# Routing weights applied to the hidden layer, experts summed in PSUM, in a graph layer with a mixture of experts

### What does this kernel compute?

```python
xn = _layernorm(x)
x = x + _L0_gnn_ref(xn, ...) + _L0_mix_ref(xn[None], ...)[0]
t = _layernorm(x)
probs = softmax(t @ router_w.T)
rw, re = top_k(probs, 2);  rw = rw / max(rw.sum(-1), 1e-12)
combine = zeros((N, 8)).at[arange(N)[:, None], re].set(rw)
out = t
for e in range(8):
    h = gelu(t @ w1[e] + b1[e], approximate=False)
    y = h @ w2[e] + b2[e]
    out = out + combine[:, e:e + 1] * y
x = x + out
```

### Which lines change?

The 128 x 8 weights of a batch are split in f16 parts, turned on TensorE into `cT` (24 rows), and spread by a matmul with `sel` over all partitions for one expert (`routing_wide`). VectorE multiplies the gelu output by that (`scaled`), and the f16 copy and the difference are taken of the product. The down products of the eight experts of a batch stay in two PSUM banks; b2 goes in with the weights at e == 0; one add per half batch brings them into `acc`. `acc` is one buffer, filled later, and `hT` is two. A slot now takes three turns, with the copy and the split in the second. ScalarE makes the copy (`hidden_hi`) after the Sign copy `one_hot_turned` and the small Exp behind it.

```diff
-        DOWN_AT = {t + 1: k for t, k in UP_AT.items()}
-        ADD_AT = {t + 2: k for t, k in UP_AT.items()}
+        SCALE_AT = {t + 1: k for t, k in UP_AT.items()}
+        DOWN_AT = {t + 2: k for t, k in UP_AT.items()}
+        ADD_AT = {t + 3: b for t, (b, e) in UP_AT.items() if e == X - 1}
...
+        def near_norm(s):
+            return s in FIRST or s + 1 in FIRST or s + 2 in FIRST
...
# ScalarE
                 if s in UP_AT:
                     hidden(*UP_AT[s])
-                    hidden_hi(*UP_AT[s])
+                if s - 1 in FIRST:
+                    routing_sb(FIRST[s - 1])
                 if s + 2 < NS:
                     one_hot_turned(s + 2)
                     if s in UP_AT:
                         act.activation(ready[:, s:s + 1], epsc[:, :], ACT.Exp)
+                if s in SCALE_AT:
+                    hidden_hi(*SCALE_AT[s])
...
+                if s + 2 in ADD_AT:
+                    unscaled(ADD_AT[s + 2], 0)
+                if s + 1 in ADD_AT and len(halves(ADD_AT[s + 1])) > 1:
+                    unscaled(ADD_AT[s + 1], 1)
...
# TensorE
+            def routing_turned(b, u):
+                pe.wait_ge(m_parts, b + 1)
...
+                pe.matmul(bank[2][:, 0:n], sel[:, e, :], cT[:, 0:n], start=True, stop=True).then_inc(m_wide, 1)
...
                 for c in range(n):
-                    of = bank[Y_BANK[i % 2]][:, c * D:(c + 1) * D]
-                    pe.matmul(of, onesq[:, :], b2p[:, e * D:(e + 1) * D], start=True, stop=False)
+                    of = bank[Y_BANK[h]][:, c * D:(c + 1) * D]
+                    if e == 0:
+                        pe.matmul(of, cT[:, (j + c) * P:(j + c + 1) * P], b2s, start=(c == 0), stop=False,
+                                  skip_group_check=True)
...
                 if s in UP_AT:
                     up(*UP_AT[s])
+                if s in SCALE_AT and not near_norm(s) and s - 1 not in FIRST:
+                    routing_wide(*SCALE_AT[s], s)
                 if s + 2 < NS:
                     turn(s + 2)
+                if s in SCALE_AT and near_norm(s):
+                    routing_wide(*SCALE_AT[s], s)
+                if s - 1 in FIRST:
+                    routing_turned(FIRST[s - 1], s)
...
+                if s - 1 in FIRST:
+                    routing_wide(*SCALE_AT[s], s)
                 if s in DOWN_AT:
                     down(*DOWN_AT[s], 0)
...
# VectorE
+            def scaled(b, e):
+                k, n = slot(b, e), of_batch[b] * P
+                dve.wait_ge(m_g, 2 * k + 2)
+                dve.wait_ge(m_wide, k + 1)
+                h_ = hT[k % 2][:, :, 0:n]
+                dve.tensor_tensor(h_, h_, bank[2][:, 0:n].rearrange("p (a n) -> p a n", a=1).to_broadcast([P, 2, n]),
+                                  ALU.mult).then_inc(m_scaled, 1)
...
-                for c in range(n):
-                    a_ = acc[b % 2][:, j + c, :]
-                    ins = dve.scalar_tensor_tensor(a_, bank[Y_BANK[i % 2]][:, c * D:(c + 1) * D], comb[:, b % 2, j + c, e:e + 1],
-                                                   a_, ALU.mult, ALU.add)
-                ins.then_inc(m_add, 1)
+                dve.tensor_tensor(acc[:, j:j + n, :], acc[:, j:j + n, :],
+                                  bank[Y_BANK[h]][:, 0:n * D].rearrange("p (j c) -> p j c", j=n), ALU.add
+                                  ).then_inc(m_add, 1)
...
                     values(s + 2)
+                if s - 1 in FIRST:
+                    combine(FIRST[s - 1])
+                if s in SCALE_AT and not near_norm(s) and s - 1 not in FIRST:
+                    scaled(*SCALE_AT[s])
                 if 0 <= s < NS:
                     for g in range(GS * s, GS * s + GS // 2):
                         add_up(g)
...
+                if s in SCALE_AT and near_norm(s):
+                    scaled(*SCALE_AT[s])
                 if s + 2 < NS:
                     shifts(s + 2)
-                if s in ADD_AT and len(halves(ADD_AT[s][0])) > 1:
-                    add(*ADD_AT[s], 1)
+                if s - 1 in FIRST:
+                    scaled(*SCALE_AT[s])
...
-                if s in UP_AT:
-                    split(*UP_AT[s])
+                if s in SCALE_AT:
+                    split(*SCALE_AT[s])
```

More of the change, by code:

```diff
@@ L114, in graph_layer @@
         free = 2 * WE
-        b2p = big[:, free:free + X * D // 2].bitcast(F16)
-        free += X * D // 2
+        XK = 3 * X
+        b2s = big[0:XK, free:free + D // 2].bitcast(F16)
+        free += D // 2
         PE_ = 2
         PIECES = X // PE_
-        hT = big[:, free:free + 2 * NB * P].rearrange("p (f n) -> p f n", f=2)
-        hTp = [big[:, free + (n + 1) * 2 * NB * P:free + (n + 2) * 2 * NB * P].bitcast(F16).rearrange(
+        hT = [big[:, free + n * 2 * NB * P:free + (n + 1) * 2 * NB * P].rearrange("p (f n) -> p f n", f=2) for n in range(2)]
+        hTp = [big[:, free + (n + 2) * 2 * NB * P:free + (n + 3) * 2 * NB * P].bitcast(F16).rearrange(
             "p (b f n) -> p b f n", b=2, f=2) for n in range(2)]
-        assert free + 6 * NB * P <= 2 * W * P
+        assert free + 8 * NB * P <= 2 * W * P
         stages = [big[:, free + n * PE_ * 2 * D:free + (n + 1) * PE_ * 2 * D].rearrange("p (e h f) -> p e h f", e=PE_, h=2)
                   for n in range(2)]
-        stageb = big[0:33, free:free + X * D]
+        stageb = big[0:XK, free:free + D]
         free += 4 * PE_ * D
@@ L128, in graph_layer @@
                   for n in range(2)]
-        assert X * D <= 4 * PE_ * D and free + 4 * (D + 1) <= 2 * W * P
+        assert free + 4 * (D + 1) <= 2 * W * P
         wraw = big[:, 0:8 * D].rearrange("p (n c) -> p n c", n=8)
@@ L345, in graph_layer @@
         place[0] = extra
-        acc = [part(NB, D) for _ in range(2)]
+        acc = part(NB, D)
+        sel = part(X * P // 2).bitcast(F16)[0:XK].rearrange("p (e f) -> p e f", e=X)
+        cT = part(NB * P // 2).bitcast(F16)[0:XK]
+        chl = part(NB * XK // 2).bitcast(F16).rearrange("p (j k) -> p j k", j=NB)
         fdp = sb("fdp", [P, 2, ST], F16)
@@ L372, in graph_layer @@
         CR = 2 * CW
[L374 removed]
+        loaded = {n: sem("loaded_" + n) for n in ("edges", "neighbours", "raw", "weights", "experts0", "experts1", "b2", "list")}
         filled, padded = sem("filled"), sem("padded")
@@ L388, in graph_layer @@
         std_done, rstd_done = sem("std_done"), sem("rstd_done")
-        (n_xn, n_xt, n_xnT, n_wh, n_fd, n_hi, n_less, n_lo, n_bias, n_sum, n_mean, n_var, n_ones) = (
-            sem("n_" + k) for k in ("xn", "xt", "xnT", "wh", "fd", "hi", "less", "lo", "bias", "sum", "mean", "var",
+        (n_xn, n_xt, n_xnT, n_wh, n_fd, n_less, n_lo, n_bias, n_sum, n_mean, n_var, n_ones) = (
+            sem("n_" + k) for k in ("xn", "xt", "xnT", "wh", "fd", "less", "lo", "bias", "sum", "mean", "var",
                                     "ones"))
@@ L411, in graph_layer @@
         w_hi, w_lo, b_parts = sem("w_hi"), sem("w_lo"), sem("b_parts")
[L412 to L415, removed]
+        m_st, m_ag, m_sd, m_rs, m_x2, m_acc, m_xt, m_xhi, m_xlo, m_lg, m_lcopy, m_diff, m_ex = (
+            sem("m_" + k) for k in ("st", "ag", "sd", "rs", "x2", "acc", "xt", "xhi", "xlo", "lg", "lcopy", "diff", "ex"))
+        m_up, m_g, m_hi, m_lo, m_y, m_add = (sem("m_" + k) for k in ("up", "g", "hi", "lo", "y", "add"))
+        m_parts, m_parts_ps, m_parts_T, m_wide, m_scaled = (
+            sem("m_" + k) for k in ("parts", "parts_ps", "parts_T", "wide", "scaled"))
         m_out = [sem(f"m_out{i}") for i in range(2)]
@@ L473, in graph_layer, with halves_before, scaled_before @@
         Y_BANK = (7, 1)
+        def halves_before(b):
+            return sum(len(halves(k)) for k in range(b))
+        def near_norm(s):
+            return s in FIRST or s + 1 in FIRST or s + 2 in FIRST
+        def scaled_before(s):
+            return sum(t < s for t in SCALE_AT)
         def scored(u):
@@ L598, in _ @@
                     sp.wait_ge(w_lo, 2 * PIECES)
-                    for n in (0, 32):
-                        sp.dma_start(stageb[n:n + 1, :], b2.rearrange("(a e) d -> a (e d)", a=1)
-                                     ).then_inc(loaded["b2"], 16)
+                    for n in range(3):
+                        sp.dma_start(stageb[n * X:(n + 1) * X, :], b2).then_inc(loaded["b2"], 16)
                 if s + 1 in A_AT:
@@ L747, in node_row @@
                     act.activation(tabh[q][:, D + 1:D + 2], valid[:, 0:1], ACT.Copy, scale=0.0)
-                act.copy(tabh[q][:, 0:D], of[:, 0:D]).then_inc(n_hi, 1)
+                act.copy(tabh[q][:, 0:D], of[:, 0:D])
                 act.activation(tab[q][:, D + 1:D + 2], of[:, D:D + 1], ACT.Copy, scale=valid[:, i:i + 1])
@@ L869, in norms, with unscaled, routing_sb @@
                     x_w = xs[:, ds(w, 1), :].rearrange("p a c -> p (a c)")
[L870 to L873, removed]
+                    act.activation(x2[:, j, :], x_w, ACT.Identity, bias=rsb[:, b % 2, 2, j:j + 1],
```

(71 more changed lines are left out.)

57 lines of the change are left out of this document (32 added, 25 removed).

### Where does the old version spend its time?

The page is one execution under the profiler, slowest core; times in us unless marked ns, Lnnn a source line. Parts: engine busy times, 40 slices in busy tenths (PEclk is TensorE's granted clock), DMA queues, the critical chain, the costliest instruction groups (busy, mean ns, idle before and its releaser), DMA issues.

```text
span 1981.9 us, 39862 instructions
## 1 busy us (share of the span) xinstructions
PE 1625.4 (82%) x13588; PEld 1238.9 (63%) x13588; DVE 1638.5 (83%) x3780; ACT 977.5 (49%) x2300; POOL 1030.3 (52%) x988
## 2 busy tenths in 40 slices
PE   3688888576996788888678888888897978899998
PEld 2566676465774576766546666666565656666666
DVE  5989898964778788887989999999999999976665
ACT  5431322132333333323357676767676667755565
POOL 3000000745777776776777777777777767700000
PEclk9798989797999799989889999999999999999999
DMA  6021211124765554443333434343433336930000
GB/s 194 7 76 42 73 50 57 45 87 125 197 182 139 147 147 123 119 111 98 103 103 98 110 94 106 93 106 95 103 93 102 93 100 87 89 37 11 12 12 14
DMA packets 121457, 182.19 MB, mean 92 GB/s; under 512 B 21490, under 2 KB 91902, under 8 KB 121214
## 3 DMA queue, kind: packets, MB, share of 16 engines
q0 software_dynamic: 45312, 120.06, 26.3%
q1 hardware_dynamic: 75904, 59.25, 9.5%
HBM read 152.43 MB, written 26.63 MB: 90 GB/s over the span
## 4 chain that ended last, share of the span: by engine, by line
DVE 49%; PE 27%; issue 13%; ACT 3%; DVEq 3%; DMA 2%; POOL 2%; SPq 1%; ACTq 0%; POOLq 0%
DVE mloc L1666 6%; PE banks L1283 5%; PE banks L1299 4%; DVE scr L1688 4%; DVE work L1860 4%; DVE big L1847 3%; PE banks L1027 3%; DVE big L1575 3%; PE banks L1203 2%; DVE big L1570 2%; DVE work L1644 2%; DVE scr L1522 2%; DVE work L1661 2%; DVE work L1575 2%; DMA work<-table,tiles 2%
## 5 line engine op out<-in xcount | busy, mean ns | idle before, releaser
L687 POOL DMA_INDIRECT work<-table,tiles x904 | 943.5, 1044 | 340.4 <-issue 250.5
L1299 PE MATMUL banks<-big 128*128 128x256 f16 x2352 | 311.9, 274 | 2.1 <-issue 2.1
L1283 PE MATMUL banks<-scr,big 128*128 128x512 f16 (+1 forms) x1248 | 275.7, 370 | 3.1 <-issue 2.8
L1168 PE MATMUL banks<-work,scr 128*128 128x257 f16 x904 | 258.2, 286 | 4.3 <-DVE scr L1688 4.3
L1169 PE MATMUL banks<-work,scr 128*128 128x256 f16 x904 | 259.4, 287 | 0.0
L1170 PE MATMUL banks<-work,scr 128*128 128x257 f16 x904 | 257.7, 285 | 0.0
L1299 PEld LDWEIGHTS banks<-big 128*128 128x128 f16 x2352 | 231.4, 98 | 33.7 <-issue 2.4
L822 ACT ACTIVATE work<-banks 128x1024 f16<-128x1024 f16 x113 | 115.5, 1022 | 246.6 <-DVE mloc L1666 246.6
L1688 DVE SCALAR_TENSOR_TENSOR scr<-scr,gg,banks 128x257 f32<-128x257 f32 x452 | 217.0, 480 | 13.9 <-PE banks L1170 5.8
L1283 PEld LDWEIGHTS banks<-scr,big 128*128 128x128 f16 x1248 | 117.2, 98 | 123.7 <-issue 8.9
L1847 DVE TENSOR_TENSOR big<-big 128x1024 f16<-128x1024 f32 (+1 forms) x104 | 120.8, 1161 | 72.6 <-ACT big L902 71.1
(11 more groups left out here) (345 smaller groups left out, 3585.0 us busy)
## 6 DMA issues: line engine op xcount, KB each, us to landing
work<-table,tiles POOLq DMA_INDIRECT x904
scr<-normed_cols SPq DMA_DIRECT2D x98, 128.0 KB
table<-big SPq DMA_DIRECT2D x49, 129.0 KB, 2.1
normed_rows<-scr SPq DMA_DIRECT2D x49, 128.5 KB, 2.7
big<-normed_rows SPq DMA_DIRECT2D x49, 128.5 KB
normed_cols<-big SPq DMA_DIRECT2D x49, 128.0 KB, 1.7
xs<-in_x_dram SPq DMA_DIRECT2D x4, 1536.0 KB, 15.1
out_dram<-work SPq DMA_DIRECT2D x48, 128.0 KB
```

The source lines that it names most:

```text
L687: pool.indirect_dma_start(G[:, r, j, :], None, table, bass.IndirectOffsetOnAxis(ap=col[:, t:t + 1], axis=0)).then_inc(rows_in[r // GS], 16)
L1168: pe.matmul(of[:, 0:D + 1], hi, Gh[:, r, j, 0:D + 1], start=(j == 0), stop=False)
L1283: mm = pe.matmul(bank[5 + f][:, 0:n * P], w1p[pw][:, e, h, f * P:(f + 1) * P], x2p[b % 2][px][:, h, 0:n * P], start=(h + m == 0), stop=(h ...
L1299: mm = pe.matmul(of, hTp[ph][:, k % 2, f, (j + c) * P:(j + c + 1) * P], w2p[pw][:, e, f, :], start=False, stop=(f == 1 and m == 2))
```

### What were the times without the change?

| | before |
|---|---|
| median of 3 runs | 1981.78 us |
| profiled execution | 1983.71 us, span 1981.9 us |
| PE, DVE busy | 82%, 83% |
| ACT, POOL busy | 49%, 52% |
| 1200 to 1500 us: PE, DVE, ACT busy | 258.16, 279.40, 208.68 us of 300 |
| 1760 to 1860 us: PE, DVE, ACT busy | 96.55, 63.69, 58.81 us of 100 |
| granted PE clock in these two | 0.98, 1.00 |

### Faster or slower?

Run time went up by 5.7%.

The changed kernel takes 2093.71 us (median, 2089.77 to 2097.76), the kernel before, run with it, 1982.4 us. The ratio is 1.0568, with a 95% interval of 1.0547 to 1.0589: 111 us slower.

The account below looks back on a forecast made before the run. The prediction took VectorE to set the pace until about 1745 us and TensorE after that. It summed 1982 + 37 (edge turns) + 10 (tail) to about 2025 us and predicted 2022 us, range 1985 to 2050.

Parts of the forecast that it names:

- VectorE saves 0.25 us a slot in edge turns: Edge turns: four 0.44 us multiply-adds give way to one 1.22 us multiply plus about 0.25 us, saving 0.25 us per slot.
- The late f16 copy makes VectorE wait, 0.85 us a turn: Edge turns: the split waits for the copy behind ScalarE's other work, 1.7 us in a plain turn, 0.85 us mean.
- Edge part +37 us: Edge turns: wait less saving, net +0.6 us in some 62 turns, +37 us.
- Tail: a plain slot gains 0.22 us: Expert tail: a slot drops four 0.11 us bias matmuls for one 0.22 us broadcast, -1.8 us a batch.
- Tail: TensorE waits 2.5 us for the routing in each batch: Expert tail: in a batch's second slot PE waits about 2.5 us for the whole routing, where nothing waited before.
- The strongest way to the other side: Whole kernel: late copy mostly covered, savings on DVE and PE stay, about 1960 us; faster by over 0.5% given 0.15.

### Why the prediction had the direction and missed the size

The forecast was 2022 us, range 1985 to 2050; the kernel took 2093.7 us against 1982.4 before. Slower was right, and 40 us of loss were forecast where 111 came. The forecast's own terms, 1982 + 37 + 10, add up to 2029 us, not to the 2025 that it wrote nor to the 2022 that it gave; that is 7 us and does not explain the miss. The edge part below is the 63 turns that hold both edges and an expert slot, the tail what follows them.

**The main cause is a new wait of VectorE for TensorE, once a slot in about half of the edge turns and again in the tail.** The multiply by the routing weights reads a broadcast that TensorE makes in PSUM, in the same turn. With the multiply reading a constant of ones instead, which leaves the routing weights out and leaves all calls in their places, the kernel took 2031.7 us, 62 us less; with the f16 copy early as well it took 2002.5 us, where the kernel with the copy early and the wait in place took 2082.8, 80 us more. So the wait is worth 62 to 80 of the 111 us: 34 to 54 in the edge part and 25 to 29 in the tail. That is more than the 22.9 us for which VectorE visibly stands ahead of the multiply from 1020 to 1745 us. The wait is handed on: in the same stretch TensorE waits for the add-ups that VectorE does next for 4.3 us in the kernel before, 38.7 in the changed one and 24.7 with the constant. How much of the difference this makes was not measured apart. The forecast priced the multiply by its length and named no wait for it. That was the step that failed.

- *VectorE saves 0.25 us a slot in edge turns.* Some of it came: the multiply took 1.22 us as priced, and VectorE's busy time in the edge part fell by 8.7 us (680.4 to 671.7) where 62 x 0.25 = 15.5 were forecast. (The terms, 4 x 0.44 less 1.22 and 0.25, give 0.29 and not 0.25.)
- *The late f16 copy makes VectorE wait, 0.85 us a turn.* The wait is there, 1.67 us in an edge turn against 1.7 forecast, and 41.5 us from 1020 to 1745 us (46.2 from 1017 to 1826, where 62 turns at 0.85 us would make 53). What it costs is less than what it shows: with the copy put back ahead of the Sign copy the time fell by 11 us only, to 2082.8, since the wait for the broadcast grew from 22.9 to 58.5 us. Without the wait for the broadcast, the late copy cost 29 us (2031.7 against 2002.5). The two waits partly hide each other, and the sum of the two in the trace is not the sum of what each is worth.
- *Edge part +37 us.* It was +69 (735 to 804 us). With the wait for the broadcast taken away, 34 of the 69 went. In the changed kernel the multiply also stands ahead of the add-ups in most turns, so TensorE waits for those: 1.31 us in one turn at 1453 us. Moved behind them and behind the batch's add, it gave 32 us (2061.9), 10 of it in the edge part and 18 in the tail. Moving the broadcast ahead of the up matmuls, on the kernel with all three reorderings, gave nothing (2045.7 against 2044.2): the wait went to the reduction of the turned scores. There the broadcast had to wait until VectorE had read the scores out of the PSUM bank that the two share, for 23.3 us in all. So none of the orders tried takes the loss away; the runs show that it goes when VectorE need not wait for the broadcast, and not which link would have to go while the routing weights stay in. A bank of its own for the broadcast was not tried.
- *Tail: a plain slot gains 0.22 us.* It gained nothing: 5.64 us against 5.65. The broadcast holds TensorE for 0.32 us (1925.57 to 1925.89 us), not 0.22, and the up group ahead of it for 2.69 us instead of 2.59, which takes up the four bias matmuls of 0.11 us that went.
- *Tail: TensorE waits 2.5 us for the routing in each batch.* It waited 2.18 + 0.67 us. Two things were missed. The add of a batch stands on VectorE behind the multiply of the next slot, and TensorE waits 2.07 us for it. And after both waits TensorE ran at a lower granted clock, 0.60 and 0.67 in the two stretches where it had been 1.00, that is for part of them at the lower of its two levels, 1.2 instead of 2.4 GHz: 24 down matmuls took 4.30 us instead of 2.63, and the 28 of the next slot 5.26 us instead of 3.06 before the change. Of these 2.20 us the clock took 1.48: at full clock, with the multiply moved behind the add, the 28 took 3.78 us. The other 0.72 us come with the four b2 matmuls, which have 24 rows now, one ahead of each six down matmuls. That makes 2.18 + 0.67 + 1.67 + 2.07 + 2.20 = 8.8 of the 9.4 us by which a batch grew (58.2 against 48.8). With down matmuls ahead of the routing weights the kernel took 2084.7 us; with the multiply behind the add, the tail fell from 270 to 252 us. The tail is 45 us longer where 10 were forecast.

The fall of the clock agrees with what the Trainium skill says in "TensorE: Matmul & The Clock Gate", Part 1, What's actually happening: "the default state is throttled, and activity releases the throttle". In the changed kernel each fall in the tail came after waits of TensorE, of 2.18 + 0.67 us and of 2.07 us; in other kernels here the same waits were in some batches followed by full clock.

That the multiply's wait passes to the add-ups behind it agrees with the same page of the Trainium skill, Part 1, Architectural detail: the array is 16× 32×32, not 1× 128×128, by which ScalarE and VectorE take their instructions strictly in order; in the turn at 1451 us the trace shows the multiply waiting 0.62 us and the add-ups starting 1.14 us after it (1451.29 to 1452.43 us).

The strongest way to the other side, 1960 us, did not come about: even with both waits gone the kernel took 2002.5 us, 20 us above the one before. Its edge part was 746 us against 735, both counted from the first turn with a slot, its tail 240 against 225. In the tail TensorE still waited 1.38 + 0.67 us for the routing at a batch's start. Where the 10 us of the edge part went was not looked for; two kernels with the same calls there differed by 6.

### What carries over to other kernels?

When an operation moves to an operand that another engine makes in the same turn, price the wait and not only the length: here four multiply-adds were replaced by one multiply that is 0.5 us shorter, and a wait that cost 62 to 80 us. When an engine has two waits in a turn, taking away the larger in the trace can give little, because the other takes its place; test them in all four combinations before naming the cause. And after a wait of TensorE look for slower matmuls: in a batch of the changed kernel's tail they added 1.67 + 1.48 us to 4.92 us of waits.

### What did the runs show of the hardware?

Waits of 2.18 + 0.67 us and 2.07 us were each followed by a stretch at a granted clock of 0.60 and 0.67, in a part of the kernel where the clock before the change was 1.00 (1760 to 1981 us), although it had waits of 0.86 us there. Not every such wait is followed by a fall. With the copy early, the 28 matmuls behind the same wait of 2.07 us took 3.77 us (1901.63 to 1905.40 us), as at full clock; with the multiply behind the add, the 24 behind 2.18 + 0.67 us took 5.09 us in one batch and 2.63 in the next. What decides it stays open. With the down matmuls ahead of the routing, only the 0.67 us wait was left at the second slot, and the up group behind it took 2.70 us (1903.31 to 1906.01 us), as at full clock.

A matmul of 24 rows and 512 columns held TensorE for 0.32 us to the next start, where one of 128 rows by 512 columns takes about 0.22 (12 in 2.59 us in the kernel before). Why was not tried. The Trainium skill says in "TensorE: Matmul & The Clock Gate", Why this matters for your kernels, that a single matmul of 32 rows takes as long as one of 128. The distance to the next start is longer here, and the measured one is used; it may hold the change from one shape to the other.
